# Subtracting the second query block's row maximum on VectorE instead of in TensorE, with three products of other stages placed ahead of the values

### What is the reference?

```
h = layernorm(x) * (1 + ca) + sa
q, k, v = split(h @ Wqkv + bqkv)                  # 16 heads of 8
att = einsum('bhqd,bhkd->bhqk', q, k) / sqrt(8) + bias    # causal
y = einsum('bhqk,bhkd->bhqd', softmax(att), v)
x = x + ga * (y @ Wproj + bproj)
...
out = x + gb * ffn(layernorm(x) * (1 + cb) + sb)
```

### Which lines change?

VectorE subtracts the maximum of query block 1 in place, after the maxima of the head, in all heads (`BY_DVE`; `BY_ACT`, the like for block 2 on ScalarE, is empty). The two products with the negative identity for block 1 go, one in each of the first two banks, and in `turn` the blocks whose maximum is already subtracted come last in each key block. In the heads 4, 5 and 8 the values now come after the product of the other stage (the transposes of the output, the query product, the projection) instead of ahead of it. In the batches outside the loop the extra increment after a wait is left out.

```diff
--- before.py
+++ after.py
@@ -54,6 +54,8 @@
 STAGES = 2 * GROUPS
 HALF = H // 2
 BY_POOL = (2, 6)
+BY_ACT = ()
+BY_DVE = tuple(range(H))
 KR = HD * TERMS
 FEAT = 2 * 16
 UPPER = P // 2
@@ -140,8 +142,9 @@
         probs = sb("probs", [P, 8 * CAUSAL])
         biased = sb("biased", [P, 2, CAUSAL])
         rowmax = sb("rowmax", [P, 2, NQ], bf16)
-        last_max = sb("last_max", [P, 2, 1])
-        neg_max = sb("neg_max", [P, 2, 1])
+        late_max = sb("late_max", [P, 2, 2])
+        second_max = sb("second_max", [P, 2, 1])
+        neg_max = sb("neg_max", [P, 2, 2])
 
 
         vaug = sb("vaug", [P, NQ, H, W])
@@ -348,6 +351,10 @@
         scores_free = sem("scores_free")
         max_ready = sem("max_ready")
         shifted = sem("shifted")
+        third_max_ready = sem("third_max_ready")
+        third_shifted = sem("third_shifted")
+        second_max_ready = sem("second_max_ready")
+        second_shifted = sem("second_shifted")
         turned_ready = sem("turned_ready")
         turned_free = sem("turned_free")
         av_done = sem("av_done")
@@ -849,7 +856,11 @@
                 u, s = b * 16 + h, h % 2
                 act.wait_ge(max_ready, u + 1)
                 last = biased[:, s, OFF[NQ - 1]:CAUSAL]
-                act.activation(last, last, ACT.Identity, bias=neg_max[:, s, :]).then_inc(shifted, 1)
+                act.activation(last, last, ACT.Identity, bias=neg_max[:, s, 0:1]).then_inc(shifted, 1)
+                if h in BY_ACT:
+                    act.wait_ge(third_max_ready, b * len(BY_ACT) + BY_ACT.index(h) + 1)
+                    third = biased[:, s, OFF[2]:OFF[3]]
+                    act.activation(third, third, ACT.Identity, bias=neg_max[:, s, 1:2]).then_inc(third_shifted, 1)
 
             def y_copy(b, pair):
                 act.wait_ge(av_done, b * 4 + 2 * pair + 2 + 2)
@@ -1028,9 +1039,10 @@
 
             V = nc.vector
 
-            def carry_wait():
-
-                dve.sem_inc(waits_passed)
+            def carry_wait(b):
+
+                if not isinstance(b, int):
+                    dve.sem_inc(waits_passed)
 
             dve.wait_ge(scale_loaded, 16 * 2)
             dve.wait_ge(consts_made, 1)
@@ -1087,7 +1099,7 @@
                     last = V.bn_stats(st[:, i, :], src[:, i, :])
                 last.then_inc(steps, 1)
                 dve.wait_ge(steps, base + 1)
-                carry_wait()
+                carry_wait(base)
                 for i in range(NQ):
                     last = V.bn_aggr(m[:, i, :], st[:, i, :])
                 last.then_inc(steps, 1)
@@ -1122,23 +1134,41 @@
             def maxima(b, h):
 
                 u, s = b * 16 + h, h % 2
+
+                def max_of(i):
+                    if i == NQ - 1:
+                        return late_max[:, s, 0:1]
+                    if i == 2 and h in BY_ACT:
+                        return late_max[:, s, 1:2]
+                    return second_max[:, s, :] if i == 1 and h in BY_DVE else rowmax[:, s, i:i + 1]
+
                 dve.wait_ge(turned_ready, u * 3 + 3)
                 for i in reversed(range(NQ)):
                     k, c0 = (0, i * P) if i < 2 else (i - 1, 0)
                     if i:
                         dve.wait_ge(scores_ready, u * 3 + 3 - k)
-                        carry_wait()
+                        carry_wait(b)
                     n = P * (i + 1)
                     last = V.tensor_tensor_reduce(
                         out=biased[:, s, OFF[i]:OFF[i] + n], in0=score_bank[k][:, c0:c0 + n],
                         in1=bias_v[:, head_of(h), OFF[i]:OFF[i] + n], scale=1.0, scalar=MASKED, op0=ALU.add, op1=ALU.max,
-                        accum_out=rowmax[:, s, i:i + 1] if i < NQ - 1 else last_max[:, s, :])
+                        accum_out=max_of(i))
                     if i != 1:
                         last.then_inc(scores_free, 1)
                     if i == 2:
                         dve.wait_ge(scores_free, u * 3 + 4)
-                        V.tensor_scalar(neg_max[:, s, :], last_max[:, s, :], -1.0, None, ALU.mult)\
+                        V.tensor_scalar(neg_max[:, s, 0:1], late_max[:, s, 0:1], -1.0, None, ALU.mult)\
                          .then_inc(max_ready, 1)
+                    if i == 1 and h in BY_DVE:
+                        last.then_inc(second_max_ready, 1)
+                    if i == 1 and h in BY_ACT:
+                        dve.wait_ge(scores_free, u * 3 + 5)
+                        V.tensor_scalar(neg_max[:, s, 1:2], late_max[:, s, 1:2], -1.0, None, ALU.mult)\
+                         .then_inc(third_max_ready, 1)
+                if h in BY_DVE:
+                    dve.wait_ge(second_max_ready, b * len(BY_DVE) + BY_DVE.index(h) + 1)
+                    second = biased[:, s, OFF[1]:OFF[2]]
+                    V.tensor_scalar(second, second, second_max[:, s, :], None, ALU.subtract).then_inc(second_shifted, 1)
 
             def make_mods(job):
 
@@ -1470,6 +1500,14 @@
                     if i != 1:
                         last.then_inc(scores_ready, 1)
 
+            def shifted_rows(h):
+
+                return [NQ - 1] + [1] * (h in BY_DVE) + [2] * (h in BY_ACT)
+
+            def in_order(h, i0):
+
+                return [i for i in range(i0, NQ) if i not in shifted_rows(h)] + [i for i in shifted_rows(h) if i >= i0]
+
             def turn(b, h):
 
                 u, s = b * 16 + h, h % 2
@@ -1477,13 +1515,17 @@
                 for k, blocks in enumerate(BANKS):
                     pe.wait_ge(turned_free, u * 3 + k + 1)
                     for j, i0, c0 in blocks:
-                        for i in range(i0, NQ):
+                        for i in in_order(h, i0):
                             dst = turned_bank[k][:, c0 + (i - i0) * P:c0 + (i - i0) * P + P]
                             if k == 0 and i == NQ - 1:
                                 pe.wait_ge(shifted, u + 1)
+                            if k == 0 and i == 2 and h in BY_ACT:
+                                pe.wait_ge(third_shifted, b * len(BY_ACT) + BY_ACT.index(h) + 1)
+                            if k == 0 and i == 1 and h in BY_DVE:
+                                pe.wait_ge(second_shifted, b * len(BY_DVE) + BY_DVE.index(h) + 1)
                             last = mm(dst, biased[:, s, OFF[i] + j * P:OFF[i] + j * P + P], ident[:, :],
-                                      is_transpose=True, start=True, stop=(i == NQ - 1))
-                            if i < NQ - 1:
+                                      is_transpose=True, start=True, stop=(i in shifted_rows(h)))
+                            if i not in shifted_rows(h):
                                 last = mm(dst, rowmax[:, s, i:i + 1].to_broadcast([P, P]), neg_ident[:, :],
                                           start=False, stop=True)
                     last.then_inc(turned_ready, 1)
@@ -1574,7 +1616,7 @@
                         bb, g = (b, h // 4 - 1) if h >= 4 else (b - 1, 3)
                         if h == 4:
                             pe.wait_ge(misc_used, job["V"] + 1)
-                        if h % 4 < 2:
+                        if h % 4 < 2 and not (h in (4, 8) and post or h == 5 and prep):
                             values(bb, g, ((0,), (1, 2, 3))[h % 4])
                     if h == 2:
                         v_of(b, job["V"])
@@ -1586,10 +1628,12 @@
                         xT(b + 1, job["xT"])
                     if h == 4 and post:
                         natural(b - 1, 1, job["nat1"])
+                        values(b, 0, (0,))
                     if h == 5 and not prep:
                         turn_w_up(job["wup"])
                     if h == 5 and prep:
                         qk_of(0, job["q"])
+                        values(b, 0, (1, 2, 3))
                     if h == 6 and post:
                         turn_y(job["turn_y"])
                     if h == 7 and prep:
@@ -1598,6 +1642,7 @@
                         turn_w_dn(job["wdn"])
                     if h == 8 and post:
                         project(b - 1, job["proj"])
+                        values(b, 1, (0,))
                     if h == 11:
                         natural(b, 0, job["nat0"])
                     if h == 13 and post:
```

### What did one profiled run look like?

One profiled execution on the slowest core, in us unless ns is written; L12 is line 12 of the kernel. 1 busy time (PEld: TensorE's weight loads), 2 busy tenths in 40 slices (PEclk: granted clock), 3 DMA queues, 4 the chain that ended last, 5 costly groups with the idle time before them and its releaser, 6 DMA issues.

```text
span 658.0 us, 16853 instructions
## 1 busy us (share of the span) xinstructions
PE 582.7 (89%) x5165; PEld 380.6 (58%) x5165; DVE 437.7 (67%) x1829; ACT 395.5 (60%) x781; POOL 275.6 (42%) x350
## 2 busy tenths in 40 slices
PE   2876258999999999999999999999999899999970
PEld 0322135667676667667667666766766556666640
DVE  6889227577668668678777777776775774555533
ACT  5987024677677677667767766777676222444430
POOL 5466300640681661570471372172062530455550
PEclk9988758999999999999999999999999999999995
DMA  2598931452444433434443343455455763233308
GB/s 48 111 201 209 226 121 51 142 168 95 160 128 140 156 127 119 148 123 129 129 147 120 112 170 128 93 190 139 148 170 177 240 222 88 75 108 105 112 15 255
DMA packets 75487, 91.19 MB, mean 139 GB/s; under 512 B 10496, under 2 KB 59394, under 8 KB 75437
## 3 DMA queue, kind: packets, MB, share of 16 engines
q1 hardware_dynamic: 71628, 82.14, 42.9%
q0 software_dynamic: 3808, 8.43, 3.7%
HBM read 53.26 MB, written 27.77 MB: 123 GB/s over the span
## 4 chain that ended last, share of the span: by engine, by line
PE 63%; DVE 10%; issue 8%; POOL 8%; DMA 6%; SPq 3%; ACT 1%; DVEq 0%; POOLq 0%
PE turned_bank L1484 23%; PE y_bank L1501 12%; PE score_bank L1468 8%; POOL routed_out L819 7%; PE turned_bank L1487 6%; DMA xt<-in_L_attn_x_dram 2%; DMA bias<-biased 2%; PE misc L1448 2%; PE misc L1436 2%; DVE probs L1273 2%; PE turned_bank L1675 2%; DVE biased L1284 2%; PE score_bank L1660 1%; PE misc L1527 1%; PE misc L1511 1%
## 5 line engine op out<-in xcount | busy, mean ns | idle before, releaser
L1132 DVE CUSTOM_DVE_ANT_0 biased<-score_bank,bias 128x512 f32<-128x512 f32 (+3 forms) x512 | 227.8, 486 | 94.6 <-PE score_bank L1468 58.8
L845 ACT ACTIVATE probs<-turned_bank 128x512 f32<-128x512 f32 (+1 forms) x384 | 182.5, 525 | 96.4 <-PE turned_bank L1484 96.4
L1484 PE MATMUL turned_bank<-ident,biased 128*128 128x128 f32 x1280 | 220.4, 285 | 0.2 <-ACT biased L852 0.2
L1484 PEld LDWEIGHTS turned_bank<-ident,biased 128*128 128x128 f32 x1280 | 157.3, 142 | 32.5 <-issue 19.7
L1487 PE MATMUL turned_bank<-neg_ident,rowmax 128*128 128x128 bf16 x768 | 151.5, 221 | 0.0
L852 ACT ACTIVATE biased<-biased,neg_max 128x512 f32<-128x512 f32 x128 | 92.5, 723 | 24.6 <-DVE neg_max L1140 24.5
L1468 PE MATMUL score_bank<-kf,qf 48*128 48x512 bf16 (+3 forms) x512 | 72.2, 305 | 25.2 <-DMA kf<-feature_terms 18.3
L1487 PEld LDWEIGHTS turned_bank<-neg_ident,rowmax 128*128 128x128 bf16 x768 | 85.2, 111 | 0.0
L1501 PE MATMUL y_bank<-probs,vaug 128*32 128x512 f32 (+3 forms) x1024 | 82.0, 438 | 0.0
L1468 PEld LDWEIGHTS score_bank<-kf,qf 48*128 48x128 bf16 x512 | 27.8, 94 | 80.9 <-issue 35.0
L819 POOL DMA_INDIRECT routed_out<-biased,bias x47 | 45.9, 978 | 55.6 <-DVE biased L1404 52.0
(11 more groups left out here) (224 smaller groups left out, 822.1 us busy)
## 6 DMA issues: line engine op xcount, KB each, us to landing
qf<-feature_terms SPq DMA_DIRECT2D x64, 192.0 KB
kf<-feature_terms SPq DMA_DIRECT2D x64, 192.0 KB
bias<-biased SPq DMA_DIRECT2D x10, 640.0 KB, 6.5
feature_terms<-parts SPq DMA_DIRECT2D x16, 384.0 KB, 4.2
bias<-sorted_rows SPq DMA_DIRECT2D x47, 128.5 KB, 2.1
feature_terms<-parts SPq DMA_DIRECT2D x16, 256.0 KB, 4.2
bias<-_L_ffn_gate_up_proj_dram SPq DMA_DIRECT2D x16, 256.0 KB, 4.8
bias<-later SPq DMA_DIRECT2D x6, 640.0 KB, 5.5
```

Source lines behind the costliest of these rows:

```text
L845: act.activation(probs[:, c0:c0 + n], turned_bank[k][:, 0:n], ACT.Exp).then_inc(turned_free, 1)
L1132: last = V.tensor_tensor_reduce(out=biased[:, s, OFF[i]:OFF[i] + n], in0=score_bank[k][:, c0:c0 + n], in1=bias_v[:, head_of(h), OFF[i]:OFF ...
L1484: last = mm(dst, biased[:, s, OFF[i] + j * P:OFF[i] + j * P + P], ident[:, :], is_transpose=True, start=True, stop=(i == NQ - 1))
```

### How long did it take before?

| | |
|---|---|
| median of 3 runs | 659.47 us (657.07 to 660.22) |
| profiled execution | 659.73 us, span 658.0 us |
| TensorE busy | 582.7 us, 89% |
| VectorE busy | 437.7 us, 67% |
| ScalarE busy | 395.5 us, 60% |
| GpSimd busy | 275.6 us, 42% |
| TensorE from 202 to 262 us | 59.58 of 60.00 us, granted clock 1.00 |
| VectorE from 202 to 262 us | 45.63 of 60.00 us |

### What happened to the run time?

Run time went down by 1.3%.

| | before | after |
|---|---|---|
| median | 659.79 us (657.07 to 660.22, 4 runs) | 649.83 us (647.98 to 650.89, 4 runs) |
| ratio | 1 | 0.987 (95% interval 0.9847 to 0.9893) |
| profiled execution | 659.73 us, span 658.0 us | 649.46 us, span 647.7 us |
| from turn to turn of head 0, looped batches, mean | 51.36 us | 50.51 us |
| the same, batch 0, batch 1 | 54.26, 50.99 us | 52.28, 49.12 us |

A forecast was written before the change was run, and what follows sets the result against it. TensorE was taken to pace most attention heads, VectorE the others. Per looped batch 1.5 us gained against 1.5 us lost, with first and last batch somewhat ahead, 2 to 3 us in all: 657.0 us, range 648 to 667.

The forecast's parts named there:

- A product is worth 0.06 us: TensorE's turn: two bf16 products fewer per head save 0.11 to 0.12 us; eight TensorE-bound heads gain 0.9 us per batch.
- the 17.9 us that the score products waited: Attention, 240 us before the change: score products waited 37 times for VectorE's row maxima, some seven heads of 16.
- The subtraction costs 0.3 us: VectorE: one 128x256 subtraction per head, estimated 0.3 us; six delays among heads 0 to 6, 1.8 us per batch.
- The order gives back 0.6 us: Heads 10 and 11 gain about 0.6 us from VectorE's projection wait; earlier output transposes give about 0.3 us.
- Loop even: Looped batches: 1.5 us gained against 1.5 us lost; first and last batch somewhat ahead, 2 to 3 us in all.
- The way to be slower: VectorE: subtraction costs 0.4 us, delays ten heads of 16, 4 us per batch against 1.5, 668 us or more; slower 0.30.

The follow-up runs named there:

- one column: The change with VectorE subtracting in one column of 256 and block 1's sums scaled by 1/64: 642.78 us, ratio 0.9782 to the kernel before.

### Why the prediction came out right, and what it missed

A head is timed here from the start of its turn to the start of the next turn; a looped batch is one of the batches 2 to 6.

**The outcome.** The change took 1.3% off the kernel (649.83 us for 659.79 us), 8.6 us by the ratio, and the main cause is the order. With the three values placed after the other products and nothing else changed, the kernel gained 0.8%, 5.4 us, and a looped batch took 50.21 us for 51.36 us. The exchange of 256 products for the subtraction gained 0.4%, 2.4 us, when made without the order but with the increments left out, and nothing in the loop: a looped batch took 51.55 us for 51.36 us without the order, and with it 50.51 us for 50.21 us. What the exchange gains lies in the three batches outside the loop. The left-out increments gained little by themselves (0.5 us over these three batches), but they move VectorE's loop within its program, and with them put back the change took 667.35 us, as the loop's instructions were then loaded anew in every pass.

**A product is worth 0.06 us, 14 to 15 us over all heads, of which eight heads of a looped batch gain 0.9 us.** The price is right: a turn is 0.10 us shorter in the mean, 12.7 us in all. The share that counts is the term that was mis-sized. With the exchange alone the turns of a looped batch became 1.6 us shorter together, and all of it counted, not 0.9 us. Seven heads (5, 6, 8, 9, 11, 13 and 14) show it unmixed, 0.12 to 0.13 us each, 0.86 us together; in the heads 0 to 4 it was set off against the new delay. The forecast gave those nothing because it took the 17.9 us that the score products waited as waits for VectorE, in some seven heads, and priced the heads 0 to 6 as such heads. The trace before shows VectorE holding TensorE up in the heads 10 (1.14 us) and 15 (0.28 us) alone: the other waits booked to it end 1.1 to 1.6 us after VectorE had read the bank, and the long ones (0.84, 0.76 and 0.84 us in the heads 0, 7 and 12) are as long in the kernel after, in the kernels with the order alone and the exchange alone, and with one column. In 7 and 12 the turn itself stayed long, 1.43 us for 1.41, since the block that ScalarE shifts now stands third in it; the waits for ScalarE's shift went from 5 to 15 in the five looped batches, 2.8 us.

**The subtraction costs 0.3 us and delays six heads, 1.8 us per looped batch.** Right in the sum, less so in the place. The subtraction takes 0.27 us from start to start. With the exchange alone a looped batch became 0.2 us longer while its turns became 1.6 us shorter, so VectorE's delays cost 1.8 us: 1.15 us in the heads 0 to 4, 0.48 in head 10 and 0.12 in head 15. Read directly, the waits of the score products that end with VectorE's read rose by 1.9 us per looped batch, from 1.4 to 3.3 us. That in the heads 0 to 4 each delay counts in full shows in the run with a subtraction of one column, 0.14 us shorter from start to start: each of these heads became 0.11 to 0.17 us shorter, 0.69 us together. The heads 5 and 6, which the forecast counted, pay nothing. That other heads, 10 and 15, make up for them is luck.

**The order gives back 0.6 us at heads 10 and 11 and 0.3 us earlier.** Right for the order by itself: with it alone these two heads were 0.63 us shorter, because the residual addition waited 0.77 us for the projection in place of 1.96 us, and the heads 4, 5 and 8 another 0.52 us. Forecast 0.9 us per looped batch, measured 1.15 us. In the heads 4, 5 and 8 it is TensorE's own sequence of products that got shorter, by 0.15 to 0.19 us; why it does is not shown. In the whole change the heads 10 and 11 kept only 0.33 us. A subtraction stretched to 1.25 us, right ahead of the residual addition, delays it by 0.43 us against the run with one column, VectorE's next head by 0.22 us, and the subtraction of that head adds 0.14 us. The forecast had counted no subtraction against this gain.

**Loop even, 2 to 3 us from the batches outside it.** A looped batch gained 0.85 us, 4.3 us over five. The forecast's terms are 0.9 us lost by the exchange (1.8 less 0.9 us) and 0.9 us gained by the order; made one at a time, the exchange lost 0.2 us and the order gained 1.15 us. The batches outside gained 4.6 us, where 2 to 3 us were forecast. The reason given, less side work, shows in batch 1: with the exchange alone its heads 0 to 4 became 0.33 us shorter together, while those of a looped batch grew by 0.62 us. Another 0.88 us lies in head 1 of batch 0. It comes with the exchange (4.85 us when made alone, 5.71 us before) and not with the order (5.62 us) or the increments (5.68 us) alone; why is open. TensorE's clock fell for a while in batch 0 of both profiles (granted clock 0.76 from 105 to 110 us before, 0.66 from 104 to 109 us after), so that batch is the least certain.

**The way to be slower: 0.4 us on ten heads, 668 us.** The subtraction did take 0.49 us in the mean, as 31 of 128 were stretched beyond 0.45 us, up to 1.33 us. But those of a looped batch stand mostly in the heads 7 to 9, where VectorE had had 0.7 to 1.4 us of idle time ahead of each head's maxima: with one column the periods there are the same. Of the stretching only the 0.22 us at head 10 got through. What would have made the kernel slower, and by as much as the rival said, was not on the list. The left-out increments were taken for nothing; they decide where VectorE's loop lies, and with them back in place the kernel took 667.35 us.

**The size of it all.** The direction came from the right mechanisms; the size was forecast too small, as the centre, 657.0 us, stood about a quarter of the way, and the wide range held the time at its lower end. In one point the forecast was lucky. The loop of the change happens to lie where it is not loaded anew; the same kernel with 72 more instructions of VectorE ahead of the loop took 667.2 to 667.4 us, past the upper end of the range, 667 us. Added up, the measured order (5.4 us) and exchange (2.4 us) make 7.8 us against 8.6 us by the ratio, which is the same within the intervals.

### What carries over to other kernels?

Moving work from the engine that sets the pace to one that follows close behind is priced head by head: a delay on the second engine counts in full where the first then waits for it, and not at all where it has idle time (the heads 0 to 4 against 6 to 9 here). An average busy share (75% here) says neither yes nor no, and nor does a sum of waits: look at each head for how long before the wait's end the engine named had been done. Look first at which order of independent work lets the follower start earlier: here it was worth 5.4 us and removed no work, while the removed products were worth 2.4 us and nothing in the loop. A test that shortens a step measures only the part it takes away; one column still cost half of the subtraction.

When instructions are added to or taken from an engine that runs a loop, look at the instruction queues in the profile: packets that recur within the loop go with time that no wait explains, and a comparison of two versions, one with and one without them, measures that besides the edit.

### What did the runs show of the hardware?

**Loading of a loop's instructions.** The instruction queue q14 moved packets of 8 KB; in three kernels five of them came again in each pass behind a jump back of VectorE, and the passes grew by 2.5 to 3.4 us in the mean. With the increments put back, 2.5 us of that lay in the last head, with 3.6 us of standstill on VectorE behind the jump in the pass shown, and TensorE's granted clock fell to 0.50, its lower level of 1.2 GHz, behind three of the four jumps. 72 instructions more or less switched it on: in one kernel by adding them some 190 us ahead of the loop, in one by adding them in the batches just before it, and in one by removing them there. The Trainium skill, Runtime: NRT & Kernel Launch, section Instruction fetch mechanics, says that most engines keep 32 KiB of instructions in a first-in-first-out memory, and that a taken branch to a target outside what is held forces a load before the engine can go on. The trace agrees with the stall at the loop's jump. By that page's 32 KiB, four of the packets seen would fit and five would not, which is an estimate that would explain why the place of a loop decides; the page's blocks are of 16 KiB, and here the packets are of 8 KB. What exactly fits, the runs do not settle: only two places without and three kernels with reloading were seen, and that the packets hold VectorE's instructions is read from their times alone.

**The subtraction and GpSimd.** The subtraction takes 0.35 us by itself and about 1 us beside some instructions of GpSimd, such as those that split the query and key terms. Timeline of both engines in the kernel after:

```profile
366.84 0.41 DVE L1152 CUSTOM_DVE_ANT_0 biased<-score_bank,bias 128x256 f32<-128x256 f32 x1
...
367.39 1.02 DVE L1171 TENSOR_SCALAR biased<-biased,second_max 128x256 f32<-128x256 f32 x1
...
370.04 0.97 DVE L1171 TENSOR_SCALAR biased<-biased,second_max 128x256 f32<-128x256 f32 x1
```

```profile
367.23 1.04 POOL L704 TENSOR_TENSOR parts<-rest,empty_row 128x512 bf16<-128x512 f32 x1
368.34 1.17 POOL L704 TENSOR_TENSOR parts<-rest,parts 128x512 bf16<-128x512 f32 x1
369.59 1.27 POOL L715 TENSOR_TENSOR later<-later 128x512 f32<-128x512 f32 x1
```

The first begins within GpSimd's 1.04 us and ends when that one has ended, at 368.3 us; the second ends at 371.0 us, after GpSimd's at 370.9 us. All 31 stretched subtractions are like this: each began within an instruction of GpSimd, or less than 0.06 us ahead of it, and ended 0.09 to 0.15 us after it. For 29 of them that was a TENSOR_TENSOR. Another 22 also began within an instruction of GpSimd, 13 of them a TENSOR_SCALAR and 8 a DMA_INDIRECT, and kept their length. The maxima beside them, which read the scores' banks, keep their 0.41 us. In sum over 128 heads the stretching is 18 us of VectorE's time. The Trainium skill, SBUF — State Buffer, section Who interferes with whom, says that VectorE in a mode that uses two ports shares a pair of ports with GpSimd, and that whoever is second waits for the whole instruction of the first; the ends of these rows agree, and that the subtraction runs in such a mode no trace shows.
